# Dynamic-filter convolution on 8 cores: taps handled in pairs, split transposes moved into the preceding step, and two of eight sums of products done by accumulating DMAs

**Profile.** One profiled execution on the slowest core, in us unless ns is written; L12 is line 12 of the kernel. 1 busy time (PEld: TensorE's weight loads), 2 busy tenths in 40 slices (PEclk: granted clock), 3 DMA queues, 4 the chain that ended last, 5 costly groups with the idle time before them and its releaser, 6 DMA issues.

```text
span 1009.5 us, 18474 instructions; the slowest of 8 cores (1001.9 to 1009.5 us)
## 1 busy us (share of the span) xinstructions
PE 900.3 (89%) x7234; PEld 462.5 (46%) x7234; DVE 852.4 (84%) x1115; ACT 431.8 (43%) x873; POOL 745.7 (74%) x416
## 2 busy tenths in 40 slices
PE   4999999999999999366989898989899899989896
PEld 4888888888888878211222222222222222222222
DVE  3699889999999988678898889888988898898872
ACT  1656777776777777333223222323232322221210
POOL 3357777777777777369788878887978787788770
PEclk9899999999999999666999999999999999999999
DMA  8422232233223111300113131313232223222212
GB/s 207 143 86 86 86 97 86 86 89 94 86 86 96 46 45 44 77 17 1 42 42 84 43 84 43 84 43 77 50 78 49 69 57 71 55 64 63 63 42 63
DMA packets 36896, 71.31 MB, mean 71 GB/s; under 512 B 4701, under 2 KB 21598, under 8 KB 34890
## 3 DMA queue, kind: packets, MB, share of 16 engines
q1 hardware_dynamic: 36522, 69.87, 26.5%
q10 hardware_dynamic: 288, 0.27, 0.1%
HBM read 36.31 MB, written 16.78 MB: 53 GB/s over the span
## 4 chain that ended last, share of the span: by engine, by line
PE 56%; DVE 26%; ACT 8%; issue 7%; DMA 1%; SPq 0%; POOL 0%; DVEq 0%; ACTq 0%
PE bank L530 25%; PE bank L514 13%; PE bank L449 9%; DVE bank L1010 6%; DVE work L1026 4%; PE bank L392 4%; DVE work L1019 4%; ACT work L602 3%; DVE work L821 3%; ACT work L628 2%; PE bank L478 2%; DVE work L802 2%; PE bank L413 2%; DVE work L1010 2%; DMA image<-in_x 1%
## 5 line engine op out<-in xcount | busy, mean ns | idle before, releaser
L530 PE MATMUL bank<-image,l1c 64*64 64x512 f32 x2304 | 313.4, 619 | 12.5 <-DVE work L1026 12.5
L1010 DVE TENSOR_TENSOR work<-bank,image 128x1024 f32<-128x1024 f32 (+1 forms) x231 | 276.3, 1205 | 56.8 <-PE bank L514 56.7
L449 PE MATMUL bank<-work 128*64 128x128 f32 (+1 forms) x2304 | 270.1, 268 | 0.7 <-DVE work L867 0.7
L449 PEld LDWEIGHTS bank<-work 128*64 128x64 f32 x2304 | 231.2, 138 | 18.1 <-issue 1.3
L514 PE MATMUL bank<-work,sel_sf 108*128 108x512 bf16 x585 | 185.9, 400 | 48.4 <-ACT work L693 32.5
L628 ACT ACTIVATE work<-work 128x1024 f32<-128x1024 f32 x128 | 134.2, 1048 | 52.5 <-DVE work L858 50.5
L514 PEld LDWEIGHTS bank<-work,sel_sf 108*128 108x128 bf16 x585 | 35.3, 98 | 258.2 <-issue 166.5
L1210 POOL TENSOR_TENSOR work<-l0c,work 128x1024 f32<-128x1024 f32 x45 | 106.2, 2361 | 30.8 <-PE bank L449 28.9
L530 PEld LDWEIGHTS bank<-image,l1c 64*64 64x64 f32 x2304 | 61.9, 132 | 139.9 <-issue 111.4
L693 ACT ACTIVATE work<-bank 108x1024 bf16<-108x1024 bf16 (+1 forms) x33 | 33.4, 1011 | 208.7 <-PE bank L497 208.7
L1263 POOL TENSOR_TENSOR work<-work 128x1024 f32<-128x1024 f32 (+1 forms) x33 | 77.0, 2332 | 56.6 <-DVE work L1019 56.2
(11 more groups left out here) (121 smaller groups left out, 1102.6 us busy)
## 6 DMA issues: line engine op xcount, KB each, us to landing
work<-image SPq DMA_DIRECT2D x128, 128.0 KB, 2.4
out<-work SPq DMA_DIRECT2D x64, 256.0 KB, 3.2
image<-in_x SPq DMA_DIRECT2D x14, 1024.0 KB, 6.3
work<-in_xt SPq DMA_DIRECT2D x51, 256.0 KB, 3.5
work<-in_xt SPq DMA_DIRECT2D x17, 288.0 KB, 3.8
image<-in_x SPq DMA_DIRECT2D x4, 256.0 KB, 6.8
work<-in_x SPq DMA_DIRECT2D x1, 1024.0 KB, 5.2
l1c<-in_l_const SPq DMA_DIRECT2D x1, 571.5 KB
```

The source lines that it names most:

```text
L449: mm = pe.matmul(low_ps[m % 2][C * s:C * s + C, out_lo:out_hi], xt_sb[:, NG * q + j, s, :], moving[:, lo:hi], start=(j == 0), stop=(j == N ...
L530: mm = pe.matmul(conv_ps[C * h:C * h + C, s, :], wconv_sb[C * s:C * s + C, t, :], E[C * s:C * s + C, r0:r0 + 2, dx:dx + W], start=(t == 0) ...
L1010: dve.tensor_tensor(dst.rearrange("p (r w) -> p r w", w=W), spread.rearrange("p (r w) -> p r w", w=W), E[:, r0:r0 + rows_of(i), dx:dx + W] ...
```

**Timings so far.**

| what | value |
|---|---|
| median of 3 runs | 1010.59 us (1009.6 to 1013.62) |
| profiled execution | 1011.31 us, span of its slowest core 1009.5 us |
| spans of the 8 cores | 1001.9 to 1009.5 us, mean granted TensorE clock 0.963 to 0.970 |
| busy share of the span | PE 89%, VectorE (DVE) 84%, GpSimd (POOL) 74%, ScalarE (ACT) 43% |
| from 700 to 750 us (50 us) | PE 45.78, DVE 44.00, POOL 41.92, ACT 15.15 us busy; clock 1.00; DMA share 0.27 |
| chain that ended last | PE 56%, DVE 26%, ACT 8%, issue 7%, DMA 1% |
| DMA | 71.31 MB, mean 71 GB/s |

**Computes.**

```python
# B, C, H, W = 8, 64, 256, 256; float32
sf = filter_norm_spatial(einsum('bchw,kc->bkhw', x, Ws) + bs)      # 9 taps per pixel
cf = filter_norm_channel(relu(mean(x) @ W1.T + b1) @ W2.T + b2)    # 9 taps per channel
out = 0
for t in range(9):
    u, v = t // 3, t % 3
    out = out + xp[:, :, u:u + H, v:v + W] * cf[:, :, t, None, None] * sf[:, t:t + 1]
out = where(out >= 0, out, 0.1 * out)
out = conv3x3(out, Wc, padding='SAME') + bc
return x + out
```

**Change tried.** The nine taps are handled by TensorE as pairs: two spreads, then two convolution taps. The transposes of the next step's split filters stand after the spreads of taps 6 and 7, no longer after the step's last tap. Of the eight additions of a step VectorE does one (taps 4 and 5), two are done by DMAs that GpSimd issues and that add the product of tap 1 onto that of tap 0, and tap 3 onto tap 2, in SBUF; GpSimd does the other five, in one chain onto `total`. Each tap other than 4 and 5 has its own buffer in SBUF, and the residuals have three buffers instead of four. Some of the small filter operations on VectorE and ScalarE stand elsewhere in the step.

```diff
--- before.py
+++ after.py
@@ -67,11 +67,13 @@
 
 SF_HI, SF_MID, SF_LO = slice(0, 3), slice(3, 5), slice(5, 6)
 CF_HI, CF_MID, CF_LO = slice(1, 6, 2), slice(2, 5, 2), slice(0, 1)
-CHAIN = (6, 7, 8)
-NPOOL = 6
-POOL_STEPS = 6
-FREED_AT = {1: 1, 2: 5, 3: 2, 4: 3, 5: 4}
-RSLOTS = 4
+DMA_PAIRS = ((0, 1), (2, 3))
+CHAIN = (4, 5)
+POOL_TAPS = (6, 7, 8)
+TAP_PAIRS = ((0, 1), (2, 3), (4, 5), (6, 7), (8,))
+POOL_STEPS = 5
+FREED_AT = {0: 1, 2: 2, 6: 3, 7: 4, 8: 5}
+RSLOTS = 3
 LAG = 3
 SLOPE = 0.1
 STD_SPATIAL = 1.4142135623730951 / 3
@@ -177,9 +179,8 @@
         at = 0
         cc_parts = carve(TAPS * MID).rearrange("p (t m) -> p t m", t=TAPS)
         resid = carve(RSLOTS * 1024).rearrange("p (n s f) -> p n s f", n=RSLOTS, s=2)
-        prod0 = carve(2 * 1024).rearrange("p (n f) -> p n f", n=2)
-        prod = carve((NPOOL - 1) * 1024).rearrange("p (n f) -> p n f", n=NPOOL - 1)
-        sumb = carve(1024)
+        total = carve(2 * 1024).rearrange("p (n f) -> p n f", n=2)
+        prod = {t: carve(1024) for t in (0, 1, 2, 3, 6, 7, 8)}
         sf_st = carve(2 * 512)[0:FROWS, :].bitcast(BF16).rearrange("p (n f) -> p n f", n=2)
         f4 = carve(512)
         fq = carve(16 * FR)
@@ -238,6 +239,7 @@
         spread_ready, prod_done, chain_done, pool_done, y_done, y_edge = (
             sem(n) for n in ("spread_ready", "prod_done", "chain_done", "pool_done", "y_done", "y_edge"))
         conv_ready, out_done = sem("conv_ready"), sem("out_done")
+        added = [sem(f"added{k}") for k in range(len(DMA_PAIRS))]
         resid_in = [sem(f"resid_in{j}") for j in range(RSLOTS)]
         stored = [sem(f"stored{j}") for j in range(RSLOTS)]
 
@@ -307,6 +309,10 @@
 
             first = SR * i + 2 if i else 0
             return range(first, SR * i + 2 + rows_of(i))
+
+        def slot_uses(j):
+
+            return len(range(j, NB, RSLOTS))
 
         def filter_row(f, j):
 
@@ -373,7 +379,7 @@
                     sp.wait_ge(stored[b % RSLOTS], 32 * (b // RSLOTS + 1))
                     keep_residual(b + RSLOTS)
             for j in range(RSLOTS):
-                sp.wait_ge(stored[j], 32 * (NB // RSLOTS))
+                sp.wait_ge(stored[j], 32 * slot_uses(j))
 
 
         @block.tensor
@@ -506,8 +512,8 @@
                     pe.wait_ge(f_split, i + 1)
                 if u >= 2:
                     before, tap = divmod(u - 2, TAPS)
-                    if tap in CHAIN[1:]:
-                        pe.wait_ge(chain_done, 2 * before + tap - CHAIN[0])
+                    if tap == CHAIN[1]:
+                        pe.wait_ge(chain_done, before + 1)
                     else:
                         pe.wait_ge(prod_done, u - 1)
                 for k in range(rows_of(i) // 2):
@@ -569,17 +575,19 @@
             turn_split(0)
             pe.wait_ge(sel_cf_done, 1)
             for i in range(NS):
-                for t in range(TAPS):
-                    spread_filter(i, t)
+                for pair in TAP_PAIRS:
+                    if i % 2 == 0 and i // 2 + 1 < NF:
+                        if pair[0] == 2:
+                            filters(i // 2 + 1)
+                        if pair[0] == 4:
+                            turn_filters(i // 2 + 1)
+                    for t in pair:
+                        spread_filter(i, t)
+                    if pair[0] == 6 and i + 1 < NS:
+                        turn_split(i + 1)
                     if i >= LAG:
-                        conv_tap(i - LAG, t)
-                    if i % 2 == 0 and i // 2 + 1 < NF:
-                        if t == 0:
-                            filters(i // 2 + 1)
-                        if t == 2:
-                            turn_filters(i // 2 + 1)
-                    if t == TAPS - 1 and i + 1 < NS:
-                        turn_split(i + 1)
+                        for t in pair:
+                            conv_tap(i - LAG, t)
             for b in range(NS - LAG, NB):
                 for t in range(TAPS):
                     conv_tap(b, t)
@@ -698,7 +706,7 @@
                 if i < NB:
                     act.wait_ge(resid_in[i % RSLOTS], 64 * (i // RSLOTS + 1))
                 n = rows_of(i)
-                summed = prod0[:, i % 2, 0:256 * n].rearrange("p (r w) -> p r w", w=W)
+                summed = total[:, i % 2, 0:256 * n].rearrange("p (r w) -> p r w", w=W)
                 for s in range(2):
                     lo, hi = (1 if (i, s) == (0, 0) else 0), (n - 1 if (i, s) == (NS - 1, 1) else n)
                     if 0 < i < NS - 1:
@@ -760,12 +768,11 @@
                     filt_keep(f)
                 if more and not even:
                     filt_split(f)
+                    filt_split_mid(f)
                 if i:
                     leaky(i - 1)
                 if more and even:
                     filt_square(f)
-                if more and not even:
-                    filt_split_mid(f)
                 if i < len(NORM["act"]):
                     normalise(i)
                 if more and even:
@@ -996,15 +1003,15 @@
 
                 u, n = TAPS * i + t, 256 * rows_of(i)
                 dve.wait_ge(spread_ready, u + 1)
-                if t == 0 and i >= 2:
+                if t == CHAIN[0] and i >= 2:
                     dve.wait_ge(y_done, i - 1)
                 if t in FREED_AT and i:
                     dve.wait_ge(pool_done, POOL_STEPS * (i - 1) + FREED_AT[t])
-                if t == CHAIN[0] and i:
-                    dve.wait_ge(pool_done, POOL_STEPS * i)
+                for k, (_, addend) in enumerate(DMA_PAIRS):
+                    if t == addend and i:
+                        dve.wait_ge(added[k], 16 * i)
                 spread = spread_ps[u % 2][:, 0:n]
-                dst = prod0[:, i % 2, 0:n] if t == 0 else prod[:, t - 1, 0:n] if t < NPOOL \
-                    else sumb[:, 0:n] if t == CHAIN[0] else spread
+                dst = total[:, i % 2, 0:n] if t == CHAIN[0] else spread if t == CHAIN[1] else prod[t][:, 0:n]
                 dy, dx = t // 3, t % 3
                 r0 = SR * i + dy
                 dve.tensor_tensor(dst.rearrange("p (r w) -> p r w", w=W), spread.rearrange("p (r w) -> p r w", w=W),
@@ -1014,10 +1021,8 @@
 
                 u, n = TAPS * i + t, 256 * rows_of(i)
                 dve.wait_ge(prod_done, u + 1)
-                if t == CHAIN[2]:
-                    dve.wait_ge(chain_done, 2 * i + 1)
-                dve.tensor_tensor(sumb[:, 0:n], spread_ps[u % 2][:, 0:n], sumb[:, 0:n], ALU.add)\
-                   .then_inc(chain_done, 1)
+                a = total[:, i % 2, 0:n]
+                dve.tensor_tensor(a, spread_ps[u % 2][:, 0:n], a, ALU.add).then_inc(chain_done, 1)
 
             def final(b):
 
@@ -1162,22 +1167,22 @@
                     wait_normalised(dve, row)
                 for t in range(TAPS):
                     tap(i, t)
+                    if t == CHAIN[1]:
+                        add(i, t)
                     if more and even:
-                        if t == 4:
+                        if t == 5:
                             square_sum(f)
-                        if t == 6:
+                        if t == 7:
                             filter_reciprocal(f)
-                        if t == 7:
-                            filter_normalise(f)
                     if more and not even:
-                        if t == 2:
+                        if t == 1:
                             split_residue(f)
                         if t == 4:
                             split_last(f)
-                add(i, CHAIN[1])
                 if i >= LAG:
                     final(i - LAG)
-                add(i, CHAIN[2])
+                if more and even:
+                    filter_normalise(f)
             for b in range(NS - LAG, NB):
                 final(b)
 
@@ -1236,31 +1241,29 @@
                         for k in range(NP):
                             tap_argument(n + 1, k)
 
-            def sum_step(i, o):
-
-                n, done = 256 * rows_of(i), POOL_STEPS * i
-                a, p = prod0[:, i % 2, 0:n], [None] + [prod[:, t, 0:n] for t in range(NPOOL - 1)]
-                if o == 0:
-                    pool.wait_ge(prod_done, TAPS * i + 2)
-                    pool.tensor_tensor(a, a, p[1], ALU.add).then_inc(pool_done, 1)
-                if o == 1:
-                    pool.wait_ge(prod_done, TAPS * i + 4)
-                    pool.tensor_tensor(p[2], p[2], p[3], ALU.add).then_inc(pool_done, 1)
-                if o == 2:
-                    pool.wait_ge(prod_done, TAPS * i + 5)
-                    pool.wait_ge(pool_done, done + 1)
-                    pool.tensor_tensor(a, a, p[4], ALU.add).then_inc(pool_done, 1)
-                if o == 3:
-                    pool.wait_ge(prod_done, TAPS * i + 6)
-                    pool.wait_ge(pool_done, done + 2)
-                    pool.tensor_tensor(p[2], p[2], p[5], ALU.add).then_inc(pool_done, 1)
-                if o == 4:
-                    pool.wait_ge(pool_done, done + 4)
```

(45 more changed lines are left out.)

**Predicted.** It bounded a last-stage step by TensorE (14.7 us), VectorE (about 14.3 us plus small waits) and GpSimd's ring (15.4 us), giving 15.6 us. Saving 1.2 us in 30 steps, 36 us, less about 2 us for the ramp, gave 976 us, range 950 to 1020.

**Effect.** The edit cost 4.6% of the run time.

| | before | after |
|---|---|---|
| median | 1010.1 us (1008.4 to 1013.6, 4 runs) | 1056.65 us (1052.4 to 1063.2, 4 runs) |
| ratio | 1 | 1.0462, 95% interval 1.0401 to 1.0523 |
| spans of the 8 cores, profiled execution | 1001.9 to 1009.5 us | 1041.0 to 1061.4 us |
| mean granted TensorE clock | 0.963 to 0.970 | 0.917 to 0.941 |
| one step of the last stage | 17.03 us (25 leaky functions start from 550.1 to 958.8 us) | 18.79 us (21 start from 571.8 to 947.6 us) |

The prediction was 976 us, faster, with a range of 950 to 1020 us.

A forecast was written before the change was run, and what follows sets the result against it.

The forecast's parts named there:

- a step of 15.6 us: Last stage: one step, 16.8 us before, was put at 15.6 us, with TensorE able to reach 14.7 us.
- one new ring, GpSimd's with its DMA: GpSimd, last stage: issue second DMA, 5 us landing, four additions (9.4 us), another 1 us issue: 15.4 us, just under the step.
- The strongest way to the other side: Adding DMA lands in 8 us or its issue takes 2 us: GpSimd's ring 18 us, kernel about 1045 us; slower had chance 0.2.
- the changes between spreads and convolution: TensorE, last stage: pairing leaves five changes of nine, each 0.25 us both ways, so 1.0 us less a step.
- The wait for the copy of the split: Spreads waiting for ScalarE's copy, 26.8 us in 24 steps: with transposes one pair earlier, 1.1 us a step go.
- small waits: VectorE, last stage: a pair structure leaves it small waits at each pair; no separate size given, step put at 15.6 us.
- VectorE's work: Last stage: VectorE loses one addition of 1.21 us but keeps about 14.3 us of work a step.
- 1.2 us and 36: Last stage: 1.2 us saved a step, 36 us in 30 steps, less about 2 us for the ramp.

The follow-up runs named there:

- the fast kernel with three buffers: Changed kernel with its three residual buffers, but without the adding DMAs and the waits for them, products of taps 1 and 3 left out of the sums: 979.4 us.

**Why the prediction was wrong.**

**Main cause of the outcome.** The changed kernel is 4.6% slower because its fourth residual buffer was given up while the adding DMAs delay the residual loads. With the fourth buffer put back and everything else kept, adding DMAs too, the kernel took 983 to 985 us instead of 1056.65; with four buffers and loads held back until the product of tap 5 it took 983.5 us (ratio to before 0.9748, 0.9726 to 0.9771).

**The step that failed.** The prediction summed TensorE, VectorE and GpSimd to a step of 15.6 us and named one new ring, GpSimd's with its DMA. The line `RSLOTS = 4` to `3` stood in the sum at nothing, without a reason. It closes another ring, a chain of waits that comes back to its start: VectorE's final (bias and residual), store, residual load into the same buffer, leaky function (which overwrites the rows that the load reads), ScalarE's copy of the split filters, next spreads. With four buffers the load has a whole step more. Most of this was to be had from the rows of the kernel before, its store of 3.2 us and these two:

```profile
720.39 2.60 SPq L360 DMA_DIRECT2D work<-image  x4
...
work<-image SPq DMA_DIRECT2D x128, 128.0 KB, 2.4
```

The store, four issues in 2.6 us and 2.4 us to landing give about 8.2 us when no other transfer delays them, in a step of 16 us in which some 3.2 us of ScalarE's work and then the next spreads follow. That the slack behind it would be used up needed one more look at what else would be on the DMA engines at that moment.

**The adding DMAs were priced at the wrong place.** The prediction asked how long GpSimd would wait for them: 5 us to landing and 1 us for the issue, as estimates. Measured were 5.9 us and 0.97 us, and the ring about 16.1 us where 15.4 were put. It fills the step but hardly stretches it: with four buffers and these DMAs the step is 16.17 us, without the DMAs and their two additions 16.12. Their price falls on a bystander. GpSimd issues the first of a step at 749.23 us in the slow kernel's trace, SyncE the residual loads at 749.31. In the steps that go like this, every second one, the loads land in 5.8 to 6.2 us (medians; up to 8.3) instead of 2.4. The load is then in 14.3 us after the final instead of 8.4 us, and TensorE stands idle for 3.3 us. The Trainium skill's page "DMA: Bandwidth & Descriptors", section "Issuing engines are not separate DMA queues", says that transfers started by different engines end up on the same 16 DMA engines and interleave; the trace agrees, some 6 against 2.4 us.

**It takes both.** In the paired order neither half costs more than 3 us: three buffers without the adding DMAs (and their two additions) took 979.4 us, four buffers with them 983 to 985, four without them 981.15; both together 1056.65. With the missing buffer the load lands 8.4 us after the final. By an estimate from the traces it may land up to some 11 us after it: the next step's first spreads are due 14.2 us after the final in the fast kernel with three buffers (715.37 against 701.17 us) and 14.3 us after it in the slow one, and ScalarE needs some 3.2 us behind the load. The adding DMAs add 5.9 us to the 8.4 and pass that mark; each alone stays below it. Lateness of the load without any adding DMA makes such a loss too: with three buffers, the adding DMAs left out and the loads held until the product of tap 5 the kernel took 1091.2 us, in part because VectorE then waits as well. No run kept three buffers and the adding DMAs and only moved the two transfers apart. And the slack depends on the order: in the kernel before, where half of the filter split stands behind the leaky function, three buffers alone took it from 1009.05 to 1045.97 us (ratio 1.0349); that this place in the order is the reason was not tried by itself.

**How the loss grows.** A step went from 16.17 us (four buffers) to 18.79 us. These are the stretches from 560 to 960 us of the run with four buffers and of the slow kernel (busy us of TensorE, its weight loads, VectorE, ScalarE and GpSimd, then granted clock, DMA share, GB/s):

```profile
560.00:960.00 400.00, 357.12 (x2565) 107.25 (x2569) 334.37 (x333) 104.90 (x139) 333.88 (x175) 1.00 0.62 129
...
560.00:960.00 400.00, 333.43 (x2220) 97.78 (x2224) 291.74 (x286) 96.74 (x123) 288.45 (x151) 0.92 0.55 114
```

TensorE's idle time rises from 1.7 to 3.1 us a step, in which the late copy now holds it for 1.8 us (37.7 us in 21 steps). Its busy time rises from 14.4 to 15.7 us a step, as the granted clock falls from 1.00 to 0.92; right after an idle time of 3.28 us a pair's 16 convolution matmuls took 3.69 us instead of 1.95, at a granted clock of 0.50. The Trainium skill's page "TensorE: Matmul & The Clock Gate", section "What's actually happening", has a gate that lets through either all pulses, 2.4 GHz, or half of them, 1.2 GHz; a granted clock of 0.50 and 3.69 against 1.95 us agree.

**The strongest way to the other side** was put at about 1045 us, near the time that came, but for a reason that was not there: a landing of 8 us or an issue of 2 us that would stretch GpSimd's ring to 18 us. In the slow kernel it is the leaky function that waits for the residual load, and GpSimd's ring fits into 16.2 us, so that number was near by luck. A right size with a wrong mechanism would have led to the wrong repair.

**What held, and what was mis-sized.** Pairs save on the changes between spreads and convolution: two taps take 2.85 us instead of 3.12, 1.1 us a step for four changes less, predicted 1.0. The wait for the copy of the split, 1.1 us a step, is gone once no load is waited for. But a step then takes 16.13 us, not 15.6: TensorE waits 1.0 us a step for VectorE's addition on the bank of tap 5 (25.2 us in 25 steps), which the prediction had only as "small waits", and 0.6 us for the final (14.2 us in 25). VectorE's work was put at 14.3 us; its 373.11 us in the 25 steps before, less one addition of 1.21, give 13.7, and 13.5 was measured with four buffers, so this did not set the step. The step before was 17.03 us, not 16.8. So the gain of order and DMAs is 0.9 us a step, 27 us in 30 steps, where 1.2 us and 36 were forecast; the four runs of the paired order that do not lose by late loads are 25 to 30 us under the kernel before.

**What to carry to other kernels.**

Price every constant that a diff touches, not only the operations: a buffer less is a new dependence from the release of one use to the fill of a later one, and its ring (release, store, load, reader, what stands behind the reader in its engine's order) is to be summed beside that of each engine. An engine that waited 5 us a step for a load lost nothing here, while one that waited 11 us in every second step went with a loss of 73 us in all; ask how much slack stands behind the wait, not whether there is one. When work moves to the DMA engines, ask whose transfers it meets, and when, before asking how long its own issuer waits.

**What the runs showed of the hardware that was not expected.**

- An adding DMA of 512 KB within SBUF, issued by GpSimd, lands in 5.9 us (4.5 to 8.0 from 600 to 950 us) and holds GpSimd for 0.97 us. In the slow kernel from 600 to 1000 us these DMAs take 31.9% of the 16 engines' time for 23.07 MB, and the plain transfers of the same stretch 23.6% for 22.55 MB: 1.3 times as much per byte. The Trainium skill's page "DMA: Bandwidth & Descriptors", section "Anatomy of one DMA — SWDGE (gpsimd) path", has a fit for GpSimd's DMAs of about 2.0 us plus the bytes at 436 GB/s, an estimate of 3.2 us for 512 KB; the measured 5.9 us is nearly twice that, and the measurement decides.
- The same traffic lengthens its neighbours most when it meets them. In the slow kernel the four residual loads of a step took 5.8 to 6.2 us (medians) when issued 0.1 to 0.3 us behind the first adding DMA, and 2.4 to 3.2 us in the steps between, issued 1.4 to 2.7 us ahead of it. With four buffers and the loads held until the product of tap 5 they were issued 1.8 to 2.6 us behind the second adding DMA and took 3.2 us (2.8 to 4.3). The delay falls on the issues too: four of them take 4.7 to 5.0 us of SyncE's queue in the steps that meet, and mostly 2.6 us in the others.
